# A two-block vision kernel: the stretch behind the last image's experts gets its own order of work

## What was changed

Behind the last image's experts, the slots shared with the similarity stage's schedule are replaced by an order of their own: the layer norm, transposes and offset convolution of image 7 come between the late tiles of image 6, its transposes use four PSUM banks instead of one, and the second group of offsets has a bank of its own. The choice rounds go two a tile at three tiles, and the finals of images 0 to 6 go one a tile over three pairs of buffers, the third laid over the expert weights. The last chunk's routing product goes to a bank and a semaphore of its own, and the last image is combined and stored in two halves.

```diff
-LAST_FINAL = (20, 20, 21, 22, 22, 23, 24)
+LAST_FINAL = (16, 17, 18, 19, 20, 21, 22)
+LAST_ROUNDS = (8, 9, 9, 10, 11, 11, 12, 13, 13, 14, 15)
...
-        fin_x = (routed(x1_flat), routed(xin_flat))
...
+        dead = w12[:, :].bitcast(f32)
+        fin_x = (routed(x1_flat), routed(xin_flat), routed(dead))
...
+        NFIN = 3
...
             load_back(0)
+            load_back(1)
             for k in range(B - 1):
-                if k + 1 < B - 1:
-                    load_back(k + 1)
+                if k + 2 < B - 1:
+                    load_back(k + 2)
                 sp.wait_ge(s["fin_ready"], k + 1)
...
-            sp.wait_ge(s["fin_ready"], B)
-            sp.dma_start(route_dram(o, LAST), fin_x[q]).then_inc(s[f"out_stored{q}"], 16)
...
+            for half in range(2):
+                sp.wait_ge(s["fin_ready"], B + half)
+                r = slice(half * RT // 2, (half + 1) * RT // 2)
+                sp.dma_start(route_dram(o, LAST)[:, r, :], fin_x[q][:, r, :]).then_inc(s[f"out_stored{q}"], 16)
...
# VectorE
-            for j in range(BPH + 2):
-                for u in range(SPB):
-                    geo_prepare(LAST, j, u)
-                    if j < NLATE and u == MIX_ADD:
-                        sample_add(PREV, late_tile(j))
-                    for piece in range(5):
-                        if j < NLATE - 1 and MIX_WEIGH[piece] == u:
-                            weigh(PREV, late_tile(j) + 1, piece)
+            ln_invert("g", LAST, 0)
+            for q in range(4):
+                ln_scale("g", xln, 0, q)
+            late_weigh(1, range(3))
+            for q in range(4):
+                split_l("g", LAST, 0, q)
+            late_weigh(1, range(3, 5))
+            sample_add(PREV, late_tile(0))
+            late_weigh(2)
+            sample_add(PREV, late_tile(1))
+            late_weigh(3)
+            for g in range(2):
+                positions_floor(LAST, g)
+                for step in range(4):
+                    positions_part(g, step)
+                sample_add(PREV, late_tile(2 + g))
+                if g == 1:
+                    late_weigh(4)
+                corners_index(g)
+                corners_mask(g)
+                corners_weights(g, 0)
+                corners_weights(g, 1)
+            sample_add(PREV, late_tile(4))
...
-                if 8 <= t < 8 + ROUNDS:
-                    round_try(0, B - 1, t - 8)
-                    round_take(0, B - 1, t - 8, 0)
-                if t == 8 + ROUNDS:
+                for i in range(ROUNDS):
+                    if t == LAST_ROUNDS[i]:
+                        round_try(0, B - 1, i)
+                        round_take(0, B - 1, i, 0)
+                if t == LAST_ROUNDS[-1]:
                     choose_end(0, B - 1, 0)
...
             tail_norm(NCH - 1)
-            tail_out(LAST, NCH - 1)
+            dve.wait_ge(s["route_done"], 1)
+            tail_route(LAST, NCH - 1, S[1])
             dve.drain()
             choose_start(B - 1, 1, ROUNDS + 2)
+            tail_out(LAST, NCH - 1)
...
-            final(LAST, fin_x[LAST % 2], yw)
+            for half in range(2):
+                r = slice(half * RT // 2, (half + 1) * RT // 2)
+                final(LAST, fin_x[LAST % NFIN][:, r, :], yw[:, r, :], r)
...
# ScalarE
-            for j in range(BPH):
-                for u in range(SPB):
-                    geo_prepare(LAST, j, u)
-                    for stage in range(3):
-                        if j < NLATE and MIX_EVAC[stage] == u:
-                            sample_evac(PREV, late_tile(j), stage)
+            for q in range(4):
+                act.wait_ge(s["g_scaled"], 4 * LAST + q + 1)
+                geo_table(q)
+                if q < 3:
+                    late_evac(0, (q,))
+            for q in range(4):
+                cast_h("g", LAST, 0, q)
+            for c in range(NCH):
+                geo_evac(LAST, c)
+            late_evac(1, (0, 1))
+            offsets_cm(LAST, 0)
+            offsets_tm(LAST, 0)
+            late_evac(1, (2,))
+            offsets_cm(LAST, 1)
+            offsets_tm(LAST, 1)
+            for j in range(2, NLATE):
+                late_evac(j, range(3))
...
# TensorE
-            for j in range(BPH):
-                for v in range(0, SPB, 2):
-                    geo_prepare(LAST, j, v)
-                    for stage in range(4):
-                        if j < NLATE and MIX_SAMPLE[stage] == v:
-                            sample(PREV, late_tile(j), stage)
+            late_sample(0, range(4))
+            for c in range(NCH):
+                geo_transpose(LAST, c)
+            offsets(LAST, 0, range(0, 5))
+            late_sample(1, (0,))
+            offsets(LAST, 0, range(5, TAPS))
+            late_sample(1, (1,))
+            offsets(LAST, 1, range(0, 4))
+            offsets_transpose(LAST, 0)
+            late_sample(1, (2,))
+            offsets(LAST, 1, range(4, TAPS))
+            late_sample(1, (3,))
+            offsets_transpose(LAST, 1)
+            for j in range(2, NLATE):
+                late_sample(j, range(4))
...
                 for t in range(CT):
-                    mm(bank[0:RP, CT * C + 2 * t:CT * C + 2 * t + 2], xf[:, (c * CT + t) * RP:(c * CT + t + 1) * RP], wr2[:, :])
+                    route = S[1] if n == 2 * NCH - 1 else bank
+                    ins = mm(route[0:RP, CT * C + 2 * t:CT * C + 2 * t + 2], xf[:, (c * CT + t) * RP:(c * CT + t + 1) * RP], wr2[:, :])
+                if n == 2 * NCH - 1:
+                    ins.then_inc(s["route_done"], 1)
+                    count(ROUNDS + 3, 1)
                 pe.wait_ge(s["gelu_done"], f * (2 * NCH) + 2 * c + 2)
```

More of the change, by code:

```diff
@@ L94, in metaformer_kernel @@
         w_mix = sb("w_mix", [C, C])
[L95 to L98, removed]
+        w12 = sb("w12", [128, 4 * E * HID], f16)
+        w1h, w1l, w2h, w2l = (w12[:, i * E * HID:(i + 1) * E * HID] for i in range(4))
         w3s = sb("w3s", [HID, E, C])
@@ L148, in metaformer_kernel @@
         sq = work[:, 4 * IWM:12 * IWM].rearrange("p (q b n) -> p q b n", q=4, b=2)
-        fin_x = (routed(x1_flat), routed(xin_flat))
-        fin_y = (work[0:RP, 6 * 512:6 * 512 + RT * C].rearrange("p (t c) -> p t c", c=C), routed(xln_flat))
+        dead = w12[:, :].bitcast(f32)
+        fin_x = (routed(x1_flat), routed(xin_flat), routed(dead))
+        fin_y = (work[0:RP, 6 * 512:6 * 512 + RT * C].rearrange("p (t c) -> p t c", c=C), routed(xln_flat), routed(dead[:, RT * C:2 * RT * C]))
         silu = work[:, 0:2 * 512].rearrange("p (q n) -> p q n", q=2)
@@ L201, in metaformer_kernel @@
             fup_done gelu_done fdown_done fout_read tdown_done tout_read yw_done skip_added x3_stored yw_stored
-            count_in count_done tie_in tie_done x3_back0 x3_back1 yw_back0 yw_back1 bias_zero ident_loaded fin_ready out_stored0
-            out_stored1""".split()}
+            count_in count_done tie_in tie_done x3_back0 x3_back1 x3_back2 yw_back0 yw_back1 yw_back2
+            bias_zero ident_loaded fin_ready out_stored0 out_stored1 out_stored2 route_done""".split()}
         gath = (s["gath0"], s["gath1"])
@@ L410, in load_back @@
             def load_back(k):
-                q = k % 2
-                if k >= 2:
-                    sp.wait_ge(s[f"out_stored{q}"], 16 * (k // 2))
+                q = k % NFIN
+                if k >= NFIN:
+                    sp.wait_ge(s[f"out_stored{q}"], 16 * (k // NFIN))
                 sp.dma_start(fin_x[q], route_dram(x3_dram, k)).then_inc(s[f"x3_back{q}"], 16)
@@ L418, in _ @@
             load_back(0)
+            load_back(1)
             for k in range(B - 1):
-                if k + 1 < B - 1:
-                    load_back(k + 1)
+                if k + 2 < B - 1:
+                    load_back(k + 2)
                 sp.wait_ge(s["fin_ready"], k + 1)
-                sp.dma_start(route_dram(o, k), fin_x[k % 2]).then_inc(s[f"out_stored{k % 2}"], 16)
-            q = LAST % 2
+                sp.dma_start(route_dram(o, k), fin_x[k % NFIN]).then_inc(s[f"out_stored{k % NFIN}"], 16)
+            q = LAST % NFIN
             sp.wait_ge(s["skip_added"], 4 * LAST + NCH)
-            sp.dma_start(whole_tiles(x3_dram[LAST]), xB[q][:, 0:T - 1, :]).then_inc(s["x3_stored"], 16)
-            sp.dma_start(last_tile(x3_dram[LAST]), xB[q][0:REM, T - 1, :]).then_inc(s["x3_stored"], 16)
+            sp.dma_start(whole_tiles(x3_dram[LAST]), xB[LAST % 2][:, 0:T - 1, :]).then_inc(s["x3_stored"], 16)
+            sp.dma_start(last_tile(x3_dram[LAST]), xB[LAST % 2][0:REM, T - 1, :]).then_inc(s["x3_stored"], 16)
             sp.wait_ge(s["x3_stored"], 32 * B)
-            sp.wait_ge(s[f"out_stored{q}"], 16 * (LAST // 2))
+            sp.wait_ge(s[f"out_stored{q}"], 16 * (LAST // NFIN))
             sp.dma_start(fin_x[q], route_dram(x3_dram, LAST)).then_inc(s[f"x3_back{q}"], 16)
-            sp.wait_ge(s["fin_ready"], B)
-            sp.dma_start(route_dram(o, LAST), fin_x[q]).then_inc(s[f"out_stored{q}"], 16)
```

(102 more changed lines are left out.)

## The program it belongs to

```python
# x: (8, 56, 56, 64), eight images of 3136 tokens with 64 channels
x = x + conv0(ln(x))          # all-pairs similarity, relu squared, times x W
t = tokens(x)
t = t + moe(ln(t))            # 16 experts, the two best of each token
x = image(t)
x = x + dcn(ln(x))            # deformable 3x3 convolution:
#   om = conv3x3(ln(x)) gives offsets and masks; each of 9 taps of a token
#   takes the 4 pixels around its shifted position, weighed, times mask
t = tokens(x)
u = ln(t)
w = u @ wr + br               # routing weight of each token
sel = top_k(w, 3136 // 2)[:-1]                  # per image, one fewer is used
y = (gelu(u @ w1 + b1) @ w2 + b2) * w           # for the selected tokens alone
return y_at_selected + u + t  # u: the second block's skip (the input is ln(t) + t)
```

## Where the time went without the edit

| | |
|---|---|
| median of 3 runs | 4095.86 us (4093.54 to 4108.44) |
| the profiled execution's own time | 4094.89 us |
| its span in the profile | 4093.1 us |
| busy over the span: TensorE, VectorE, ScalarE, GpSimd | 86%, 75%, 59%, 49% |
| busy from 3950 to 4000 us: TensorE, VectorE, GpSimd | 33%, 57%, 69% |
| granted TensorE clock, 3400 to 3500 us | 1.00 |
| granted TensorE clock, 3800 to 4093 us | 0.50 |
| mean busy share of the DMA engines, 3850 to 3900 us | 0.28 |
| the same, 3950 to 4000 us | 0.97 |

### Profiler output for the unedited kernel

One profiled execution on the slowest core, in us unless ns is written; L12 is line 12 of the kernel. 1 busy time (PEld: TensorE's weight loads), 2 busy tenths in 40 slices (PEclk: granted clock), 3 DMA queues, 4 the chain that ended last, 5 costly groups with the idle time before them and its releaser, 6 DMA issues.

```text
span 4093.1 us, 58290 instructions
## 1 busy us (share of the span) xinstructions
PE 3505.1 (86%) x21688; PEld 1885.2 (46%) x21688; DVE 3083.8 (75%) x4894; ACT 2405.6 (59%) x4152; POOL 1995.9 (49%) x1805
## 2 busy tenths in 40 slices
PE   5979997999899999999899999999899999945431
PEld 2434444454545445454545455544545455524321
DVE  6466577987699688977798678978798678855775
ACT  5746774577656776577656775577556765522110
POOL 0000064664456364655466464646466465657760
PEclk8989997999799999999899989999899989956555
DMA  4000122232222332231222332232222322235355
GB/s 114 1 8 1 40 75 70 78 100 60 72 79 86 77 96 62 79 100 57 78 80 78 81 94 63 82 88 68 77 79 75 81 83 71 86 102 134 89 126 109
DMA packets 374810, 314.91 MB, mean 77 GB/s; under 512 B 312672, under 2 KB 317024, under 8 KB 374528
## 3 DMA queue, kind: packets, MB, share of 16 engines
q0 software_dynamic: 85248, 231.33, 18.8%
q1 hardware_dynamic: 289280, 79.88, 9.1%
HBM read 279.30 MB, written 57.69 MB: 82 GB/s over the span
## 4 chain that ended last, share of the span: by engine, by line
PE 65%; DVE 12%; ACT 8%; DVEq 4%; issue 4%; POOL 3%; DMA 2%; SPq 1%; ACTq 0%
PE PS L1551 59%; PE PS L1755 3%; POOL G L452 3%; DVEq L492 2%; PE PS L1587 2%; DVE G L490 2%; DVE work L918 2%; DVE G L496 1%; ACT work L1371 1%; DVE small L904 1%; ACT small L1416 1%; DVE st L458 1%; DMA out<-xin 1%; PE PS L1591 1%; ACT xn_hl L1289 1%
## 5 line engine op out<-in xcount | busy, mean ns | idle before, releaser
L452 POOL DMA_INDIRECT G<-corner_table,index x1800 | 1995.4, 1109 | 1962.6 <-DVE index L708 674.7
L1371 ACT ACTIVATE work<-PS 128x768 f32<-128x768 f32 (+2 forms) x800 | 651.7, 823 | 279.1 <-PE PS L1551 225.6
L1443 ACT ACTIVATE work<-PS,descale 128x512 f32<-128x512 f32 (+2 forms) x896 | 566.9, 633 | 417.2 <-PE PS L1551 404.2
L818 DVE TENSOR_TENSOR work<-work 128x768 f32<-128x768 f32 (+2 forms) x496 | 480.2, 972 | 297.2 <-PE PS L1551 245.5
L918 DVE SCALAR_TENSOR_TENSOR work<-PS,descale,work 128x512 f32<-128x512 f32 (+2 forms) x896 | 603.2, 679 | 132.6 <-ACT work L1443 124.2
L1551 PE MATMUL PS<-work,xm 128*64 128x400 f32 (+3 forms) x3200 | 622.9, 502 | 0.0
L490 DVE TENSOR_TENSOR G<-G,corner_w 128x768 f32<-128x768 f32 x600 | 561.8, 952 | 64.5 <-DMA G<-corner_table,index 63.1
L1551 PE MATMUL PS<-xn_hl,xn_hh 128*128 128x384 f16 (+2 forms) x1600 | 543.9, 340 | 48.1 <-ACT work L1371 39.6
L1551 PE MATMUL PS<-xn_hl,xn_ll 128*128 128x384 f16 (+2 forms) x1600 | 539.4, 338 | 0.0
L1551 PE MATMUL PS<-work,w3s 128*64 128x384 f32 (+2 forms) x1792 | 435.9, 565 | 4.4 <-DVE small L904 4.4
L1449 ACT ACTIVATE small<-PS 128x512 f32<-128x512 f32 (+2 forms) x448 | 243.2, 543 | 237.8 <-PE PS L1551 237.1
(11 more groups left out here) (262 smaller groups left out, 4927.1 us busy)
## 6 DMA issues: line engine op xcount, KB each, us to landing
G<-corner_table,index POOLq DMA_INDIRECT x1800
corner_table<-rows_scratch SPq DMA_DIRECT2D x32, 784.0 KB
corner_table<-G SPq DMA_DIRECT2D x8, 841.0 KB, 8.5
xin<-x SPq DMA_DIRECT2D x8, 768.0 KB, 5.6
rows_scratch<-xln SPq DMA_DIRECT2D x8, 768.0 KB
x_scratch<-xB SPq DMA_DIRECT2D x8, 768.0 KB
yw_scratch<-yw SPq DMA_DIRECT2D x7, 784.0 KB, 6.6
x<-x_scratch SPq DMA_DIRECT2D x4, 784.0 KB, 6.5
```

The lines of the kernel that those rows point to most:

```text
L452: GP.indirect_dma_start(G[0:rows, n % 2, tap * 4 * C:(tap + 1) * 4 * C], None, tables[b % 2], bass.IndirectOffsetOnAxis(ap=index[0:rows, c ...
L818: V.tensor_tensor(sq[0:rows, u % 4, :, 0:n], relu[0:rows, u % 2, :, 0:n], relu[0:rows, u % 2, :, 0:n], ALU.mult).then_inc(s["sq_dve"], 1)
L1371: A.activation(relu[0:rows, u % 2, :, 0:n], PS[u % 2][0:rows, :, 0:n], ACT.Relu).then_inc(s["relu_done"], 1)
L1443: A.activation(silu[:, e % 2, 0:w], S[e % 2][:, 0:w], ACT.Silu, scale=descale[:, MOE1:MOE1 + 1]).then_inc(s["silu_done"], 1)
```

## Measured

New time over old: 0.9958, so close to no change.

Over 20 runs each the kernel took 4081.48 us (4074.98 to 4094.37) after the change and 4101.38 us (4091.66 to 4114.55) before it: ratio 0.9958, 95% interval 0.9947 to 0.9969, that is 17 us (13 to 22) less; the medians lie 19.9 us apart. The forecast was 26.5 us less, and 4069 us.

A forecast was written before the change was run, and what follows sets the result against it. From 3585 us on, GpSimd's gathers for the last image were taken to set the pace, held up by VectorE. Gains of 14 (preparation), 7 (middle) and 5.5 (end), 26.5 us off 4095.9, gave 4069 us, 8 in 10 between 4053 and 4084.

The forecast's parts named there:

- 14 us from the preparation: Before image 7's first gather: with four banks and offsets first, its indices would be ready at about 3633 us, gaining 14 us.
- Tiles 8 to 15 take 147 us instead of 120, for the second rounds and the earlier end of the choice: Image 7's tiles 8 to 15: second rounds cost about 5 us each, and some 13 us of choice moves from tile 19.
- finals go one a tile, at gather pace, 7 x 13.05 = 91 us: From tile 16 on: one final a tile at 13.05 us of gathers, 91 us, without 24.5 us of waiting for reloads.
- 370 us for the stretch: Image 7, first gather to last weighing: some 370 us predicted, against 377 us in the trace of before.
- The middle gains 7 us against 377: From first gather to last weighing of image 7: some 370 us instead of 377, so 7 us gained.
- The end gains 5.5 us, as 2 + 1.5 + 2: After the last weighing: no final before the last addition 2 us, last choice before down product 1.5, output in halves 2.
- The way to a slower kernel that the prediction named: Finals and gathers share DMA engines, 16.4 us a tile instead of 13.05, first gather stays late: 4106 us; slower had 0.05.

## Afterwards

### Why the prediction came out larger than the gain

The change makes the kernel 17 us faster (ratio 0.9958, 0.9947 to 0.9969), and the main cause is the earlier start of the last image's gathers. From the start of that image's statistics to its first gather it took 62.7 and 62.1 us in two executions of the kernel before, 45.9 and 46.8 us in two of the kernel after. With the new preparation alone it took 46.9 us, and the kernel was faster than before by a ratio of 0.9979 (0.9965 to 0.9993). With all of the change but the preparation the ratio was 0.9995 (0.9979 to 1.001). The prediction said 26.5 us and 4069 us; 4081.48 us was measured. That this lies in its range, 4053 to 4084, says little for its terms, as the median of before over 20 runs is 5.5 us above the one that it started from. It gave 0.66 to a gain of over 0.5%, and the gain was 0.42%. Point by point:

- "14 us from the preparation": 15 to 17 us. The mechanism is as said: the first gather waits for its indices, and these were written 61.9 us after the start of the statistics before and 45.1 us after it now. They still come last, 0.74 us ahead of the first gather in both kernels.
- "Tiles 8 to 15 take 147 us instead of 120, for the second rounds and the earlier end of the choice": 142.6 us from the start of tile 8's weighing to that of tile 16's, against 119.8. The mechanism is as said. VectorE limits there, and GpSimd waits on its buffers for 41.3 us in all after the change, 26.2 us before.
- **The step that failed: "finals go one a tile, at gather pace, 7 x 13.05 = 91 us".** From the start of tile 16's weighing to that of tile 23's it took 105.3 and 105.0 us in two executions. The pace was taken from all 25 tiles of the kernel before, in most of which no final runs. Each final is two VectorE operations over 112x1792 with two inputs in SBUF, 2.02 us each, and a gather issued during one lasts until 0.8 us after its end: 2.6 and 1.8 us instead of 0.95. Nine gathers took 14.5 to 15.1 us in tiles 19 to 23, and 18.8 us in tile 18, beside two finals. With reductions of the same length and one input in place of the pairs, the nine gathers took 11.6 to 13.8 us in those five tiles, the seven tiles 90.3 us, the stretch from first gather to last weighing 371.3 us instead of 382.7, and the kernel 4071.54 us (ratio 0.9922, 0.99 to 0.9943). So what the prediction left out is that the pairs hold up the gathers, 15 us in the seven tiles and 11 us in the whole stretch. That its 370 us for the stretch is so near to the 371.3 us without pairs is in part luck: the first eight tiles took 3.9 us more than in the execution that it was read from, and the next eight 4.4 us less than it said.
- The Trainium skill has the rule, on the page "SBUF — State Buffer", section "Who interferes with whom": "A DVE instruction with two SBUF inputs contends with a GpSimd instruction that reads SBUF". It also says that the reduction never contends on this chip. Both agree with this case: 2.6 and 1.8 us beside the pairs, 0.95 us beside the reductions. The gather's indices lie in SBUF; that it is their reading which is held up is not shown by itself.
- "The middle gains 7 us against 377": nothing was gained. 377.0 us was an execution with TensorE granted 1.00, the 2.4 GHz level, for some 20 us; a second one at 0.50, the 1.2 GHz level, took 382.2 us, and the kernel after 382.7 and 382.6 us.
- "The end gains 5.5 us, as 2 + 1.5 + 2": 5.7 us (68.0 to 62.2). From the last tile weighed to the addition of its product 7.5 became 5.2 us; from there to the first round of the last choice 15.2 became 13.7 us; from that round to the end 45.3 became 43.3 us.
- The way to a slower kernel that the prediction named put 16.4 us on a tile with a final, for finals and gathers that share the DMA engines. The price was near (15.0 us a tile), the cause was not: with nearly no reloads and stores (DMA engines at 0.25 instead of 0.78) the nine gathers still took 15.2 to 15.4 us, and the ratio was 0.996.

The rows that warn of it were in the trace of before. In its first tile beside finals, the first four gathers took 2.62, 1.80, 1.62 and 4.40 us, and all nine 17.8 us. That kernel's third and fourth final held up two gathers each (2.04 and 1.79 or 1.80 us), and the other three ran when its last gather was over.

### What to carry to other kernels

Work that is put beside GpSimd's gathers is priced in gather time as well as in its own: here a VectorE operation with two SBUF inputs held the gathers up until its end, and one of the same length with one input did not. A pace is read from tiles that have the neighbours that the new order gives them, not from the mean of all. And a stretch that is to carry a difference of a per cent of itself is read from two executions, with the granted clock beside it.

### What the runs showed of the hardware

- An indirect gather on GpSimd took 0.95 us alone, beside a reduction over 112x1792, or beside an operation that writes up to 128x512 with one of two large inputs in PSUM (165 gathers, at most 0.96 us), and ended 0.81 to 0.82 us after the end of one of the finals' operations, which have two SBUF inputs, when it was issued during it. Less load on the DMA engines did not shorten it: with the same VectorE operations 63 gathers were busy 87.3 us at a share of 0.78 and 90.4 us at 0.25.
- TensorE's granted clock in the same work differed between executions of one kernel: 1.00 from about 3734 to 3755 us in one, 0.50 in the other. TensorE had been busy 12.4 of the 14 us ahead of the rise, and 11.9 of the 14 us up to the same time in the execution without one. Up to tile 7's weighing the execution with the grant was 3.4 us shorter, and over the whole stretch to the last weighing 5.2 us of 382. What decides it stayed open, and the executions were not all on one chip.
- The images that the change doesn't touch took different times from one execution to the next, up to 9 us for one image, so that the changed stretch began 16.3 us later in the trace of the kernel after than in that of the kernel before.
